# Attention + NF4 feed-forward: another order of the quantised weight columns, and the last 384 of them quantised beside the feed-forward's first batch

## The edit

The columns are laid out w3 first, then w1 and w2 by tile of 128 hidden units. There are 64 chunks instead of 66, and step n works on chunk n; nothing is quantised in the prelude. The last 384 columns (the end of w2's tile 10) are left over: VectorE alone quantises them in the feed-forward's first batch, two levels after another at the ends of its tiles 1 to 4. The `c_rows` store moves into step 0, behind the load of step 1's m.

```diff
-W1_AT, W2_AT, W3_AT = 0, FT * H, 2 * FT * H
 W3_Q = 4
+W3_AT, W12_AT = 0, W3_Q * F
+QCOLS = W12_AT + 2 * FT * H
 CH = 256
-NCH = -(-(W3_AT + W3_Q * F) // CH)
-QCOLS = NCH * CH
-LEAD = NCH - NP
+NCH = NP
+LATE_AT = NCH * CH
+LATE = QCOLS - LATE_AT
...
@@ sync
             reload_heads(B)
             for u in range(2):
                 sp.wait_ge(m_stored[u], 8 * PAIRS)
-            store_chunk(0, 0)
-            load_chunk(2, 0)
-            sp.wait_ge(c_done, B)
-            sp.dma_start(c_rows, m["c_nat"][:, :, :, :]).then_inc(c_stored, 16)
-            sp.wait_ge(c_stored, 16)
...
                     load_m(n + 1, 1 - u, not begun)
                 if begun:
                     store_inv(n - 1, 1 - u)
+                else:
+                    sp.wait_ge(c_done, B)
+                    sp.dma_start(c_rows, m["c_nat"][:, :, :, :]).then_inc(c_stored, 16)
+                    sp.wait_ge(c_stored, 16)
                 load_c(n, u, first)
                 if begun:
                     load_inv(n - 1, 1 - u)
-                store_chunk(n + LEAD - 1, 1 - u)
-                if not last:
-                    load_chunk(n + LEAD + 1, 1 - u)
+                    store_chunk(n - 1, 1 - u)
+                    if not last:
+                        load_chunk(n + 1, 1 - u)
...
-            sp.wait_ge(chunk_out[0], 8 * (NCH - 2) + 16)
-            sp.wait_ge(chunk_out[1], 8 * (NCH - 4) + 16)
+            sp.wait_ge(chunk_out[0], 8 * (NCH - 2))
+            sp.wait_ge(chunk_out[1], 8 * (NCH - 2))
             load_dq(0)
...
+            sp.dma_start(m["late_in"][:, :], w_ffn[:, LATE_AT:QCOLS]).then_inc(late_loaded, 16)
-            with sp.Fori(1, FT) as i:
+            with sp.Fori(1, 7) as i:
                 load_dq(i)
+            sp.wait_ge(late_done, 1)
+            sp.dma_start(dq[:, LATE_AT:QCOLS], m["late_sum"][:, 1, :]).then_inc(late_out, 16)
+            with sp.Fori(7, FT - 1) as i:
+                load_dq(i)
+            sp.wait_ge(late_out, 16)
+            load_dq(FT - 1)
@@ vector: prelude(b)
-                else:
-                    compare(1, 1)
                 m_lo(HP * b + 2)
...
-                if b == 1:
-                    compare(0, 0)
                 if not more:
                     queries_lo(0, 0, 0)
-                    add_level(1, 1, 3)
...
-                    begin_chunk(0)
-                if b == 2:
-                    for i in range(4, POS):
-                        add_level(0, 0, i)
-                    begin_chunk(1)
@@ vector: step
-                c = n + LEAD
+                c = n
@@ vector: new, the last 384 columns
+            def late_levels(i):
+                below = [m["late_sum"][:, 0, :], m["late_step"][:, 0, :]]
+                above = [m["late_sum"][:, 1, :], m["late_step"][:, 1, :]]
+                for side, k, (total, step) in ((0, i, below), (1, NEG + i, above)):
+                    if side == 0 and i == NEG:
+                        continue
+                    dve.wait_ge(late_scaled, 4)
+                    after(dve, late_added, 2 * i - 2 + side)
+                    dve.tensor_scalar(total if i == 0 else step, m["late_n"][:, :], BOUNDS[k], STEPS[k],
+                                      ALU.is_gt, ALU.mult).then_inc(late_level, 1)
+                ...
+                for side, (total, step) in ((0, below), (1, above)):
+                    ...
+                    dve.tensor_tensor(total, total, step, ALU.add).then_inc(late_added, 1)
@@ vector: batch
                     split_lo(m["h_lo"][:, i % 2, :], m["hid"][:, :], m["h_hi"][:, i % 2, :]).then_inc(h_split, 1)
+                    if first and i == FT - 2:
+                        dve.wait_ge(late_out, 16)
                     if first and i + 1 < FT:
                         weights_lo(i + 1, 2)
+                    if first and i == 0:
+                        late_scale()
+                    if first and 1 <= i <= 4:
+                        late_levels(2 * i - 2)
+                        late_levels(2 * i - 1)
+                        if i == 4:
+                            late_finish()
```

More of the change, by code:

```diff
@@ L46 @@
 BLK = 64
-W1_AT, W2_AT, W3_AT = 0, FT * H, 2 * FT * H
 W3_Q = 4
+W3_AT, W12_AT = 0, W3_Q * F
+QCOLS = W12_AT + 2 * FT * H
 CH = 256
-NCH = -(-(W3_AT + W3_Q * F) // CH)
-QCOLS = NCH * CH
-LEAD = NCH - NP
-assert LEAD == 2
+NCH = NP
+LATE_AT = NCH * CH
+LATE = QCOLS - LATE_AT
+assert 0 < LATE <= H and LATE % BLK == 0
 _NF4 = np.array([-1.0, -0.6961928009986877, -0.5250730514526367, -0.39491748809814453, -0.28444138169288635,
@@ L146, in layout @@
         ("h_hi", [P, 2, S], F32R), ("h_lo", [P, 2, S], F32R),
-    ])
+        ("late_in", [P, LATE], F32), ("late_max", [P, LATE // BLK], F32), ("late_safe", [P, LATE // BLK], F32),
+        ("late_rcp", [P, LATE // BLK], F32),
+    ])
+    late_at = weights_at + 6 * HT * FP * 4 - 4 * H * 4
+    put(late_at, [("late_step", [P, 2, LATE], F32), ("late_n", [P, LATE], F32), ("late_sum", [P, 2, LATE], F32)])
     m["wq"] = m["x_all"][:, NT - TB:NT, :].rearrange("p t d -> p (t d)")[:, 0:2 * HT * P].rearrange("p (k c) -> p k c", k=HT)
@@ L221, in block_kernel @@
             sem(n) for n in ("gate_psum", "up_psum", "silu_done", "hid_done", "h_hi_done", "h_split"))
+        late_loaded, late_scaled, late_level, late_added, late_done, late_out = (
+            sem(n) for n in ("late_loaded", "late_scaled", "late_level", "late_added", "late_done", "late_out"))
         down_psum, down_rows, out_read, out_done, stored = sem("down_psum"), sem("down_rows"), sem("out_read"), sem("out_done"), sem("stored")
@@ L351, in load_dq @@
                     sp.wait_ge(wt_psum, 3 * i - 1)
-                for k, at in ((0, W1_AT), (1, W2_AT)):
-                    sp.dma_start(m["dq_in"][:, k, :], dq[:, bass.ds(at + i * H, H)]).then_inc(dq_loaded, 16)
+                for k in range(2):
+                    sp.dma_start(m["dq_in"][:, k, :], dq[:, bass.ds(W12_AT + (2 * i + k) * H, H)]).then_inc(dq_loaded, 16)
                 after(sp, wt_psum, 3 * i)
@@ L365, in _ @@
             step(NP - 1, 1, last=True)
-            assert W3_AT + (W3_Q - 1) * F + P <= (NCH - 1) * CH
-            sp.wait_ge(chunk_out[0], 8 * (NCH - 2) + 16)
-            sp.wait_ge(chunk_out[1], 8 * (NCH - 4) + 16)
+            assert W12_AT + 2 * H <= (NCH - 3) * CH
+            sp.wait_ge(chunk_out[0], 8 * (NCH - 2))
+            sp.wait_ge(chunk_out[1], 8 * (NCH - 2))
             load_dq(0)
@@ L374, in _ @@
             load_x1(1)
-            sp.wait_ge(chunk_out[1], 8 * NCH)
-            with sp.Fori(1, FT) as i:
+            for u in range(2):
+                sp.wait_ge(chunk_out[u], 8 * NCH)
+            sp.dma_start(m["late_in"][:, :], w_ffn[:, LATE_AT:QCOLS]).then_inc(late_loaded, 16)
+            with sp.Fori(1, 7) as i:
                 load_dq(i)
+            sp.wait_ge(late_done, 1)
[4 more added lines that the diff above has]
+            load_dq(FT - 1)
             for b in range(B - 1):
@@ L890, in chunk @@
                     if beside is not None:
-                        beside(n - LEAD, i)
+                        beside(n, i)
                     after(pool, pool_step, (NEG + 1) * n + i)
@@ L895, in chunk @@
                 if beside is not None:
-                    beside(n - LEAD, NEG)
+                    beside(n, NEG)
                 pool.wait_ge(added, (POS - 1) * (n + 1))
@@ L900, in chunk @@
                 if beside is not None:
-                    beside(n - LEAD, NEG + 1)
+                    beside(n, NEG + 1)
                 pool.wait_ge(pool_step, (NEG + 1) * n + NEG + 1)
@@ L909, in beside_max @@
             def beside_max(step, i):
-                added_at = (POS - 1) * (step + LEAD)
+                added_at = (POS - 1) * step
                 if i in (1, 2, 4):
@@ L918, in beside_max @@
                 elif i == 8:
-                    pool.wait_ge(scaled, 4 * (step + LEAD) + 5)
+                    pool.wait_ge(scaled, 4 * step + 5)
             def beside_end(step, i):
@@ L926, in _ @@
             for n in range(2):
[L927 to L930, removed]
+                chunk(n, n, beside_max)
+            with pool.Fori(1, NCH // 2 - 1) as i:
                 for u in range(2):
@@ L1062, in projection_lo @@
                                          in1=f32(hi[r:P, tok]), op0=ALU.add, op1=ALU.subtract).then_inc(proj_split, 1)
[L1064 to L1068, removed]
             def prelude(b):
@@ L1081, in prelude @@
                     turned_x_lo(b + 1, 1)
-                else:
-                    add_level(1, 1, 1)
-                    add_level(1, 1, 2)
                 m_lo(HP * b + 3)
-                if b == 1:
-                    compare(0, 0)
                 if not more:
                     queries_lo(0, 0, 0)
-                    add_level(1, 1, 3)
                 projection_lo(b, 2)
@@ L1094, in prelude @@
                     turned_x_lo(b + 1, 3)
-                    if b == 2:
-                        for i in range(1, 4):
```

(42 more changed lines are left out.)

## The program it belongs to

```python
x = x + layernorm(attn(layernorm(x)))      # 32 heads, q/kv through low-rank projections, softmax, sum over heads, Wo
x = x + layernorm(ffn(layernorm(x)))

def nf4_quant_dequant(w):                  # blocks of 64 along the last axis
    flat = w.reshape(-1, 64)
    absmax = max(|flat|, axis=1)
    normalized = flat / where(absmax == 0, 1, absmax)
    idx = searchsorted(bounds, normalized) # 15 bounds between the 16 NF4 levels
    return (NF4_CODE[idx] * absmax).reshape(w.shape)

dq1, dq2, dq3 = nf4(w1), nf4(w2), nf4(w3)  # w1, w2: (1376, 512), w3: (512, 1376)
h = silu(x @ dq1.T) * (x @ dq2.T)
return h @ dq3.T
```

## Where the time went without the edit

| what | value |
|---|---|
| time, median of 3 | 1546.95 us |
| the profiled execution's own time, its span | 1546.77 us, 1545.0 us |
| busy PE, DVE, ACT, POOL | 1501.0, 1189.5, 858.9, 463.4 us |
| chain that ended last | PE 92%, DVE 4%, DMA 2%, ACT 1% |
| PE busy and granted clock, 50 to 75 us | 24.53 of 25 us, 1.00 |
| the same, 75 to 100 us | 17.83 of 25 us, 0.93 |
| the same, 100 to 125 us | 22.06 of 25 us, 0.86 |
| the same, 125 to 150 us | 25.00 of 25 us, 1.00 |
| PE and DVE busy, 1220 to 1240 us | 20.00 and 12.01 of 20 us |
| one comparison of 256 columns (L984) | 287 ns, x462 |
| one addition of 256 columns (L998) | 422 ns, x462 |

### One profiled run, no edit

How to read it: one execution, slowest core, us unless ns; L and a number is a source line. 1 busy time by engine, 2 the same in 40 slices (tenths; PEclk the granted TensorE clock), 3 DMA queues, 4 the chain that set the end, 5 groups by cost and what they waited for, 6 DMA issues and landing times.

```text
span 1545.0 us, 29406 instructions
## 1 busy us (share of the span) xinstructions
PE 1501.0 (97%) x7572; PEld 1094.4 (71%) x7572; DVE 1189.5 (77%) x3031; ACT 858.9 (56%) x1950; POOL 463.4 (30%) x598
## 2 busy tenths in 40 slices
PE   6979999999999999999999999999979999999997
PEld 5856766767676676766767667676657888878886
DVE  6878989999899999989989899998864543434413
ACT  4456776767667676776767667676642432222211
POOL 0133444434344443444434344443410000000000
PEclk9989999999999999999999999999989999999999
DMA  8733232232322323232232322223322200010000
GB/s 276 250 108 86 65 91 71 75 87 65 96 66 77 85 67 95 65 86 76 72 90 65 93 69 81 81 65 97 97 84 77 82 31 25 0 54 0 28 1 27
DMA packets 110225, 119.91 MB, mean 78 GB/s; under 512 B 36976, under 2 KB 80112, under 8 KB 110192
## 3 DMA queue, kind: packets, MB, share of 16 engines
q1 hardware_dynamic: 109904, 118.71, 26.7%
q10 hardware_dynamic: 288, 0.79, 0.1%
HBM read 97.36 MB, written 22.02 MB: 77 GB/s over the span
## 4 chain that ended last, share of the span: by engine, by line
PE 92%; DVE 4%; DMA 2%; ACT 1%; SPq 1%; issue 0%; DVEq 0%; ACTq 0%
PE banks L394 17%; PE banks L396 16%; PE banks L395 16%; PE banks L497 14%; PE banks L483 14%; PE banks L506 3%; PE banks L472 2%; PE banks L475 2%; PE banks L474 2%; PE banks L476 2%; PE banks L473 2%; DMA x_all<-x_dram 1%; PE banks L528 1%; PE banks L518 1%; DVE w_pos L998 0%
## 5 line engine op out<-in xcount | busy, mean ns | idle before, releaser
L775 ACT ACTIVATE prob_t<-banks 128x512 f32<-128x512 f32 x512 | 305.7, 598 | 245.8 <-PE banks L483 245.8
L1232 DVE TENSOR_REDUCE negmax<-banks 128x1 f32<-128x512 f32 x512 | 349.8, 688 | 72.0 <-PE banks L396 66.5
L794 ACT ACTIVATE prob<-banks,negmax 128x512 f32<-128x512 f32 x512 | 353.1, 690 | 82.1 <-DVE negmax L1232 35.8
L893 POOL TENSOR_TENSOR w_neg<-below,w_neg 128x256 f32<-128x256 f32 x396 | 325.2, 821 | 130.2 <-DVE w_pos L998 97.1
L483 PE MATMUL banks<-ident,prob 128*128 128x128 f32 x2048 | 306.9, 272 | 2.7 <-ACT prob_t L775 2.7
L483 PEld LDWEIGHTS banks<-ident,prob 128*128 128x128 f32 x2048 | 255.2, 140 | 70.0 <-ACT prob L794 3.0
L394 PE MATMUL banks<-kv_lo,qe_hi 128*128 (+1 forms) x512 | 256.5, 501 | 1.1 <-DVE qe_lo L950 1.1
L497 PE MATMUL banks<-prob_t,c_now 128*64 128x512 f32 x1024 | 233.8, 598 | 0.0
L396 PE MATMUL banks<-kv_hi,qe_hi 128*128 (+1 forms) x512 | 201.0, 393 | 0.0
L395 PE MATMUL banks<-kv_hi,qe_lo 128*128 (+1 forms) x512 | 200.8, 392 | 0.0
L998 DVE TENSOR_TENSOR w_pos<-w_pos,above 128x256 f32<-128x256 f32 x462 | 195.2, 422 | 6.9
(11 more groups left out here) (123 smaller groups left out, 2196.9 us busy)
## 6 DMA issues: line engine op xcount, KB each, us to landing
m_now<-m_rows SPq DMA_DIRECT2D x64, 512.0 KB, 3.4
inv_sum<-inv_row SPq DMA_DIRECT2D x128, 128.0 KB, 3.0
w_in<-w_ffn_dram SPq DMA_DIRECT2D x66, 128.0 KB, 2.5
dq<-w_out SPq DMA_DIRECT2D x66, 128.0 KB, 2.4
m_rows<-m_st SPq DMA_DIRECT2D x16, 512.0 KB, 3.6
c_now<-c_rows SPq DMA_DIRECT2D x64, 128.0 KB, 3.6
dq_in<-dq SPq DMA_DIRECT2D x22, 256.0 KB, 2.7
wn_in<-wq_nope_dram SPq DMA_DIRECT2D x16, 256.0 KB, 3.4
```

The lines of the kernel that those rows point to most:

```text
L775: act.activation(m["prob_t"][:, u, s, :, t * P:(t + 1) * P], bank(4 + tau % 2).rearrange("p (j q) -> p j q", j=TB), ACT.Copy).then_inc(pro ...
L794: act.activation(m["prob"][:, tau, :], bank(tau % 4), ACT.Exp, bias=m["negmax"][:, tau:tau + 1], accum_out=m["rowsum"][:, u, tau:tau + 1]) ...
L893: pool.tensor_tensor(m["w_neg"][:, :], m["below"][:, i, :], m["minus1"][:, :] if i == 0 else m["w_neg"][:, :], ALU.add).then_inc(pool_step, 1)
L1232: dve.tensor_reduce(m["negmax"][:, tau:tau + 1], bank(tau % 4), AX_X, ALU.max, negate=True).then_inc(max_done, 1)
```

## Measured

Faster: a run takes 0.7% less time than it did.

The changed kernel took 1535.03 us (median of 4 runs, 1533.25 to 1539.31), beside 1546.59 us for the kernel before (4 runs): ratio 0.993, 95% interval 0.9914 to 0.9947. A second comparison, with 4 and 13 runs, gave 1534.11 us beside 1546.33 us, ratio 0.9925 (0.9908 to 0.9942). So the change takes 11.6 to 12.2 us off by the medians; 6.6 us were forecast, and the time lies 2 us under the range.

A forecast was written before the change was run, and what follows sets the result against it. TensorE was taken to bound the kernel, so only its waits where the prelude meets step 0 counted: 1546.95 - 5.8 (two waits) - 0.3 (other quantisation) - 1.5 (clock) + 1 (late columns) = 1540.4 us, range 1537 to 1545 us.

The forecast's parts named there:

- The bias wait: Start of step 0: TensorE's 3.3 us wait for step 1's bias goes with its load ahead of the c_rows store.
- The wait for m: Before the first queries: TensorE's 2.5 us wait for a piece of m, made after chunk 1's comparisons, goes.
- The rest of the prelude's quantisation: Prelude: about 11 us of VectorE ran while TensorE was 98% busy; gives at most half a microsecond, 0.3 us summed.
- The clock: From 75 to 125 us: clock below full loses 5 us of TensorE time; fewer gaps take 1.5 us back.
- The late columns: Feed-forward's first batch: 3.6 us per tile, four tiles, nearly fits VectorE's 3.9 us idle in each; costs 1 us.
- The strongest way to a slower kernel: Late quantisation: dependent VectorE pairs take 6 us per tile, some 11 us in all, ending at 1551 us; slower 0.04.

The follow-up runs named there:

- before with both edits: Kernel before with the c_rows store behind the second m's load and m's piece split ahead of chunk 1's comparisons: 1542.65 us, ratio 0.9982.
- before, again: Kernel before, unchanged, run once more: 1545.06 us median of 12 runs, ratio 0.9998; the profiled run took 1544.29 us.
- after, again: Kernel after, unchanged, run once more: 1534.11 us median of 4 runs.

## Review

### Why the direction was right and the size wrong

The main cause of the gain is VectorE's quantisation work for two chunks, about 15 us on its timeline, that no longer stands in the prelude. With that work alone put back into the kernel after, as operations whose result nobody used, the kernel took 1540.08 us instead of 1534.11 us: 6.0 us of the 12.2 us that lay between before and after in that comparison (5.0 us between the fastest runs). The second part is the order of transfers: the kernel before with the store of `c_rows` alone moved behind the load of the second m took 1542.74 us instead of 1545.85 us, 3.1 us. What is left, 1.7 us by the fastest runs and 3.1 us by the medians, was not tried alone.

Set beside the forecast's sum of 6.6 us: the store was to give 3.3 us and gave 3.1 us; VectorE's work was to give 4.3 us (2.5 us for the wait for m, 0.3 us for the rest, 1.5 us of clock) and gave 6.0 us; all else was to cost 1 us and gave 1.7 to 3.1 us. So the quantisation in the prelude was priced too low twice: VectorE's share, and what GpSimd's share did beside it, for which the sum had no term.

- **The bias wait: right.** The forecast took 3.3 us for the wait of TensorE behind the 3.08 us store of `c_rows`. The store alone, moved, gave 3.1 us.
- **The wait for m: the wrong thing was counted.** The forecast took 2.5 us for a wait of TensorE, because VectorE made the comparisons of chunk 1 ahead of a piece of m. With the piece put ahead of the comparisons in the kernel before, that wait was gone and the time was 1546.24 us, ratio 0.9995 (0.9982 to 1.0008); together with the store moved it was 1542.65 us, beside 1542.74 us for the store alone. The wait was only the place at which VectorE's backlog showed: with the store moved, TensorE's waits for m, `qe_lo` and the bias went only from 4.4 to 3.3 us in all, and the half clock came at 88 to 92 us instead of 83 to 88 us.
- **The rest of the prelude's quantisation: the step that failed.** The forecast gave it at most half a microsecond, 0.3 us in the sum, since TensorE was 98% busy from 50 to 75 us. That busy share came from a run in which TensorE had half clock from 35 to 45 us, and a TensorE that lags hides VectorE's backlog: in another run of the same kernel, at full clock there, it was 95% busy. From its first turn of `kv_f`, where the programs are still the same, to its turn of the fourth batch's x TensorE needed 25.40 us in that run and 23.94 us in the kernel after, 1.5 us less. From there to the first maximum of step 0 the kernel before needed 28.28 us and the kernel after 23.01 us; with VectorE's work put back it was 26.28 us, so 3.3 us of these 5.3 us are VectorE's work alone.
- **The clock: right in kind, its size left to chance.** 1.5 us were taken for clock regained. The kernel before ran at half clock behind the 2.5 us wait: six matmuls from 84 to 86 us, where the kernel after has 11. The kernel after has full clock from 76 to 94 us and falls to half only from about 95 to 103 us, around its waits of 1.1 and 1.8 us in step 0. From 75 to 125 us the clock below full amounts to 5.3 us before (0.93 and 0.86) and to 3.3 us after (0.91 and 0.96), 2.0 us less; in the second profile of the kernel after, with the same waits, it did not fall at all. What it is worth by itself is not shown. By the page "TensorE: Matmul & The Clock Gate" of the Trainium skill, "Part 1: The HAM clock gate", the throttle has two settings, half and full, and the number of slow matmuls at a kernel's start differs from run to run. The traces agree with the first, with 0.43 and 0.23 us between matmuls of 512 columns, and show the like of the second behind a wait, with a clock of 0.57 or 1.00 in one stretch of one kernel.
- **GpSimd's share: a term that the sum did not have.** The kernel after with VectorE's work back still took less than the kernel before with the store moved: 2.7 us by the medians (1540.08 and 1542.74 us), 1.7 us by the fastest runs, with intervals that overlap. Between those two lie GpSimd's share of the two chunks, the order of the columns and the late 384 columns. The traces point to GpSimd. While it worked, single additions of VectorE took 0.67 us instead of 0.42 us and one split 0.95 us instead of 0.42 us, in all 1.9 us from the turn of the fourth batch's x to the first maximum; with GpSimd's share gone and VectorE's there, that stretch took 26.28 us instead of 28.14 and 28.28 us. TensorE's wait for m was 1.9 us instead of 2.5 us, and only behind the longer one did the clock fall. GpSimd's share alone was not tried, so what it is worth in the whole kernel is argued and not shown. "SBUF — State Buffer" of the Trainium skill, in "Who interferes with whom", says that a VectorE instruction with two SBUF inputs contends with a GpSimd instruction that reads SBUF, and one with at most one SBUF input, outside the modes that use both ports, does not; the two splits agree, the one that takes an input from PSUM having kept its 0.42 us.
- **The late columns: right, and cheaper.** 1 us was counted against the change, from an estimate of 3.6 us per tile. The four comparisons and four additions took 3.0 us, and the time from the first to the last `hid` (the hidden units of a tile) in the feed-forward went from 377.25 to 377.43 us, 0.18 us more. The strongest way to a slower kernel, 6 us per tile because of operations that wait for each other, did not come about: two additions one behind the other took 1.02 us from first start to last end.
- **The measure itself.** The forecast read one profile. 35 runs of the unchanged kernel spread from 1543.06 to 1550.3 us with mean clocks of 0.984 to 0.992. Between the fastest run of before and that of after, 1543.06 and 1533.22 us, lie 9.8 us. The other 2 us or so between the medians would go with how often the clock falls to half in the start-up and in step 0; whether the change makes that rarer or its eight runs were lucky stays open. One way or the other, 9.8 us is more than was forecast.

### What to carry to other kernels

When an engine's queue runs late, the wait that it causes further on can be a symptom: here the work ahead of the instruction had to go, and a better place in the queue only moved the wait. So price work taken out of a filling phase by how far that engine lags from there to the first steady step, and not by the waits that one trace shows. A busy share near 100% behind a stretch at half clock is no proof that the other engines have slack there; look for a run at full clock. And ask what a second engine's share of the same work does to the first: here single instructions of VectorE took more than half as long again while GpSimd worked.

### What was not expected of the hardware

In the start-up all eight profiles, whichever the kernel, do the same work until 42 us, and TensorE waits for `xt_lo` until 32.6 to 34.5 us. How long it waited went with the clock that followed from 34 to 46 us:

| profile | PE's wait (us) | granted clock, 34 to 46 us |
|---|---|---|
| before with m's piece first | 3.8 | 0.57 |
| before with both edits | 3.5 | 0.57 |
| before | 2.8 | 0.57 |
| before with the store moved | 2.8 | 0.57 |
| after with VectorE's work back | 2.3 | 0.72 |
| before, again | 1.9 | 1.00 |
| after | 1.7 | 1.00 |
| after, again | 0.9 | 1.00 |

The falls stand behind the longer waits. Between the two profiles of before, whose waits are 0.9 us apart, the turn of the fourth batch's x lies 2.1 us apart. The length of the last wait does not decide it everywhere: the 3.3 us wait for the bias in the kernel before was followed by full clock from 96 to 104 us, and behind the wait of 1.8 us in step 0 the kernel after fell to half in one profile and not in the other. A kernel whose start-up stands close to such a fall has a spread of its own, which has to be told apart from what the code that is being compared does.
